# Deformable bottleneck and RBF attention: sums stored by ScalarE, loaded ahead of the residual input, a fourth slot for the second gathered tile, five pairs gathered in the front

**Trace summary.** How to read it: one execution, slowest core, us unless ns; L and a number is a source line. 1 busy time by engine, 2 the same in 40 slices (tenths; PEclk the granted TensorE clock), 3 DMA queues, 4 the chain that set the end, 5 groups by cost and what they waited for, 6 DMA issues and landing times.

```text
span 2933.5 us, 29306 instructions
## 1 busy us (share of the span) xinstructions
PE 2410.1 (82%) x10316; PEld 1960.9 (67%) x10316; DVE 1548.0 (53%) x2883; ACT 1243.5 (42%) x2429; POOL 867.7 (30%) x741
## 2 busy tenths in 40 slices
PE   7899999899577778877987787798788999987750
PEld 5787778778465667666766676576667888875640
DVE  3113115444477667767666666666666224454454
ACT  4334333333235444435444444444444224444444
POOL 0000012223334454445464655646464000000000
PEclk8999999999788889988988889899889999998875
DMA  7888889899976687768766876777686111134469
GB/s 247 250 255 232 250 245 320 293 308 318 319 271 237 218 287 262 256 216 295 256 226 237 281 243 210 273 254 237 232 284 218 63 52 44 45 117 155 155 211 393
DMA packets 320699, 679.43 MB, mean 232 GB/s; under 512 B 23272, under 2 KB 168872, under 8 KB 314152
## 3 DMA queue, kind: packets, MB, share of 16 engines
q1 hardware_dynamic: 218664, 315.03, 33.3%
q0 software_dynamic: 88064, 312.20, 31.6%
q10 hardware_dynamic: 13824, 50.34, 4.3%
HBM read 443.38 MB, written 234.09 MB: 231 GB/s over the span
## 4 chain that ended last, share of the span: by engine, by line
PE 45%; DMA 17%; DVE 13%; issue 11%; POOL 9%; ACT 5%; SPq 0%; ACTq 0%; DVEq 0%; POOLq 0%
PE bank L109 10%; PE bank L110 10%; PE bank L111 10%; POOL g L524 5%; DMA xin<-in_x 5%; PE bank L1177 4%; POOL g L528 4%; PE bank L1178 4%; PE bank L1179 4%; DVE a L826 3%; DMA acl<-acc 3%; DMA acc<-ao 2%; DMA g<-vwide,tbl 2%; DVE z L1121 2%; PE bank L1201 2%
## 5 line engine op out<-in xcount | busy, mean ns | idle before, releaser
L524 POOL DMA_INDIRECT g<-vwide,tbl x480 | 624.9, 1302 | 900.0 <-DVE a L826 530.5
L109 PE MATMUL bank<-x1h,wlh 128*128 128x512 f32 x1536 | 622.9, 406 | 42.6 <-DVE x1l L1013 42.6
L110 PE MATMUL bank<-x1l,wlh 128*128 128x512 f32 x1536 | 615.5, 401 | 0.0
L111 PE MATMUL bank<-x1h,wll 128*128 128x512 f32 x1536 | 614.6, 400 | 0.0
L547 ACT ACTIVATE g<-g,tbl 128x256 f32<-128x256 f32 x1008 | 424.8, 498 | 414.6 <-DMA g<-vwide,tbl 319.8
L826 DVE SCALAR_TENSOR_TENSOR a<-g,tbl,a 128x256 f32<-128x256 f32 x1224 | 507.8, 478 | 17.5 <-DMA g<-vwide,tbl 16.3
L109 PEld LDWEIGHTS bank<-x1h,wlh 128*128 128x128 f32 x1536 | 300.3, 195 | 112.3 <-issue 48.8
L111 PEld LDWEIGHTS bank<-x1h,wll 128*128 128x128 f32 x1536 | 298.4, 194 | 66.4
L110 PEld LDWEIGHTS bank<-x1l,wlh 128*128 128x128 f32 x1536 | 299.7, 195 | 63.6
L810 DVE TENSOR_TENSOR a<-a,g 128x1024 f32<-128x1024 f32 x196 | 239.6, 1223 | 187.1 <-ACT g L547 186.7
L1177 PE MATMUL bank<-w2h,o1h 128*128 128x512 f32 (+1 forms) x640 | 255.6, 399 | 57.5 <-ACT vb L595 57.5
(11 more groups left out here) (143 smaller groups left out, 3087.5 us busy)
## 6 DMA issues: line engine op xcount, KB each, us to landing
vwide<-vb SPq DMA_DIRECT2D x64, 1152.0 KB, 9.4
vwide<-vb SPq DMA_DIRECT2D x64, 768.0 KB, 8.6
xin<-in_x SPq DMA_DIRECT2D x64, 512.0 KB, 7.6
xf<-in_x SPq DMA_DIRECT2D x32, 1024.0 KB, 9.1
x<-xf ACTq DMA_DIRECT2D x32, 1024.0 KB, 7.5
out<-z SPq DMA_DIRECT2D x128, 256.0 KB, 4.3
xb<-x SPq DMA_DIRECT2D x38, 512.0 KB, 4.2
t<-ts ACTq DMA_DIRECT2D x64, 256.0 KB, 5.4
```

Of the source, the lines that this page charges most:

```text
L109: nc.tensor.matmul(out, wh, xh, start=first, stop=False)
L110: nc.tensor.matmul(out, wh, xl, start=False, stop=False)
L111: return nc.tensor.matmul(out, wl, xh, start=False, stop=last)
L524: pool.indirect_dma_start(slot[:].rearrange("p a c -> p (a c)"), None, d["vwide"][img], bass.IndirectOffsetOnAxis(ap=at[:, i, t, 0:1], axi ...
```

**Timings so far.**

- time, median of three runs: 2958.06 us (2945.5 to 2959.18)
- profiled execution, its own time and its span: 2935.24 us, 2933.5 us
- TensorE busy: 2410.1 us, 82% of the span
- VectorE busy: 1548.0 us, 53%
- ScalarE busy: 1243.5 us, 42%
- GpSimd busy: 867.7 us, 30%
- mean granted TensorE clock: 0.899
- moved by DMA: 679.43 MB, 232 GB/s on the mean

**Task.**

```python
# layer 0
out = relu(bn(conv1x1(x, w1)))                  # 1024 -> 256
offset = conv3x3(out, w_off, b_off)             # 18 channels
out = relu(bn(deform_conv3x3(out, offset, w2))) # 256 -> 256, 9 taps, 4 corners each
out = relu(bn(conv1x1(out, w3)) + x)            # 256 -> 1024, residual
# layer 1; n runs over all of one image
t, p, g = (einsum('oc,bchw->bohw', W, out) for W in (Wt, Wp, Wg))   # 1024 -> 512 each
att = einsum('bkn,bn->bk', [a_o * p**o for o in 0, 1, 2], g)
y = einsum('bk,bkn->bn', att, [a_o * t**o for o in 0, 1, 2])
z = einsum('oc,bchw->bohw', Wz, y)              # 512 -> 1024
out = (z - mean(z)) * rsqrt(var(z) + eps) * gn_w + gn_b + out
```

**Patch.**

- The sum of a pair was stored by GpSimd's queue, in its program behind the gathers of tap 4 of the next pair. Now ScalarE issues the store, one point (in the front two points) after the point at which VectorE folds the pair.
- The sync engine loads ACL of a chunk ahead of the two halves of the residual input XF, instead of behind them.
- From unit 66 on, the second gathered tile has four slots instead of three; it is also gathered ahead of the first.
- The front gathers 45 units (five pairs) instead of 36 (four pairs), so each pair of the loop is summed nine units earlier than before in relation to its use; five pairs are summed by VectorE alone (`ALONE`).
- For the second image five taps instead of six are stored twice (rows of 2 KB, one gather a tile); the sixth tap now takes two gathers of 1 KB rows a tile, as taps 7 to 9 did.
- In the front, one of the four input tiles of a stage is loaded and split later in the stage.

```diff
@@ -28,7 +28,7 @@
 
 
 
-WIDE = (TAPS, 6)
+WIDE = (TAPS, 5)
 
 GAMMA = 0.0001
 ALPHA2 = [(math.sqrt((2.0 * GAMMA) ** o / math.factorial(o) * math.exp(-2.0 * GAMMA))) ** 2 for o in range(3)]
@@ -49,12 +49,25 @@
     return 1 if t < WIDE[p // (PAIRS // IMGS)] else 2
 
 
-def gather_count(u):
-    return sum(gathers(v) for v in range(u % GD, u + 1, GD))
-
-
-
-ALONE = 4
+
+WIDER_FROM = 66
+
+
+def slot_of(u, i):
+    return (u - WIDER_FROM) % (GD + 1) if i and u >= WIDER_FROM else u % GD
+
+
+def slot_user(u, i):
+
+    return max((v for v in range(max(u - 2 * GD, 0), u) if slot_of(v, i) == slot_of(u, i)), default=None)
+
+
+def gather_count(u, i):
+    return sum(gathers(v) for v in range(u + 1) if slot_of(v, i) == slot_of(u, i))
+
+
+
+ALONE = 5
 
 
...
@@ -76,7 +89,7 @@
     ends, n = [], 0
     for s in range(ALLC + 2):
         for point in range(7):
-            if s == 9 and point in (4, 6) or 10 <= s <= 16 and point in (1, 3, 5, 6) or s == 17 and point < 6:
+            if s == 9 and point > 2 or 10 <= s <= 16 and point not in (0, 4) or s == 17 and point < 6:
                 n += 1
             ends.append(n)
     return ends
@@ -95,6 +108,12 @@
 
 F_ENDS = f_points()
 P_ENDS = p_points(F_ENDS[-1])
+ENDS = F_ENDS + P_ENDS
+
+
+def sums_due(k):
+
+    return [p for p in range(PAIRS) for e in [next(i for i, n in enumerate(ENDS) if n >= TAPS * p + TAPS)] if e + (2 if e < len(F_ENDS) else 1) == k]
 TAB_OPS = 22
 
...
@@ -195,6 +214,7 @@
     O2H, O2L = (m.put(n, [128, KMID, NPX], f32r, at=R5 + 32 * KB + 4 * KB * i) for i, n in enumerate(("o2h", "o2l")))
     STAGE_AT = [R5 + 68 * KB + 128, R5 + 60 * KB + 128, R5 + 64 * KB + 128]
     STAGE = [m.put(f"stage{i}", [128, 1024], at=at) for i, at in enumerate(STAGE_AT)]
+    G[1].append(m.put("g1_3", [128, 4, CMID], at=STAGE_AT[0]))
 
     WZH, WZL = m.put("wzh", [128, KIN, KCP, 128], f32r, at=R1), m.put("wzl", [128, KIN, KCP, 128], f32r, at=G_AT)
...
@@ -380,10 +400,11 @@
             for i in range(XR, 2 * XR):
                 load_x(i)
             for s in range(ALLC + 1):
-                if s < ALLC:
-                    for i in range(4 * s + 2 * XR, min(4 * s + 2 * XR + 4, 4 * ALLC)):
+                for i in range(4 * s + 2 * XR, 4 * s + 2 * XR + 3):
+                    if i < 4 * ALLC:
                         load_x(i)
                 if s == 0:
+                    load_x(2 * XR + 3)
                     pads()
                 if s == ALLC - 1:
                     for w in range(3):
@@ -393,6 +414,8 @@
                 if s:
                     for t in range(TILES):
                         store_v(s - 1, t)
+                        if t == 0 and 4 * s + 2 * XR + 3 < 4 * ALLC:
+                            load_x(4 * s + 2 * XR + 3)
                         if s == ALLC and t < 3:
                             stage(4 + t)
                 if s > 4 and s % 4 == 2:
@@ -436,10 +459,10 @@
                 if c == 0:
                     stage(12)
                 if n < ALLC:
+                    for i in range(TILES):
+                        load_acl(n, i)
                     for h in range(2):
                         load_xf(n, h)
-                    for i in range(TILES):
-                        load_acl(n, i)
                 else:
                     sp.wait_ge(fold_done, PAIRS)
...
@@ -497,9 +520,7 @@
                 at_least(pool, fold_done, p - 2)
                 pool.dma_start(TBL[p % 3][:], d["tbl"][img][:, 2 * k:2 * k + 2]).then_inc(tbl_in[p % 3], 16)
 
-            def store_acc(p):
-                pool.wait_ge(fold_done, p + 1)
-                pool.dma_start(d["acc"][p], AO[:]).then_inc(ao_out, 16)
+
 
             for u in range(UNITS):
                 p, t = divmod(u, TAPS)
@@ -515,24 +536,22 @@
                         pool.wait_ge(vb_out[b], vb_count(TILES * ALLC, b))
                 if t == 0:
                     pool.wait_ge(tbl_in[p % 3], 16 * (p // 3 + 1))
-                for i in range(2):
-                    g, slot = 2 * (u % GD) + i, G[2 * (u % GD) + i]
-                    if u >= GD:
-                        pool.wait_ge(g_used[i], u - GD + 1)
+                for i in (1, 0):
+                    g, slot = g_in[i][slot_of(u, i)], G[i][slot_of(u, i)]
+                    if u == WIDER_FROM + GD:
+                        pool.wait_ge(wl_done, 2 + GROUPS)
+                    if slot_user(u, i) is not None:
+                        pool.wait_ge(g_used[i], slot_user(u, i) + 1)
                     at = TBL[p % 3][:].bitcast(i32)
                     if gathers(u) == 1:
                         pool.indirect_dma_start(slot[:].rearrange("p a c -> p (a c)"), None, d["vwide"][img],
-                                                bass.IndirectOffsetOnAxis(ap=at[:, i, t, 0:1], axis=0)).then_inc(g_in[g], 16)
+                                                bass.IndirectOffsetOnAxis(ap=at[:, i, t, 0:1], axis=0)).then_inc(g, 16)
                     else:
                         for y in range(2):
                             pool.indirect_dma_start(slot[:, 2 * y:2 * y + 2, :].rearrange("p a c -> p (a c)"), None, d["vone"][img],
-                                                    bass.IndirectOffsetOnAxis(ap=at[:, i, t, y:y + 1], axis=0)).then_inc(g_in[g], 16)
-                if t == 4:
-                    if p:
-                        store_acc(p - 1)
-                    if p + 2 < PAIRS:
-                        load_tbl(p + 2)
-            store_acc(PAIRS - 1)
+                                                    bass.IndirectOffsetOnAxis(ap=at[:, i, t, y:y + 1], axis=0)).then_inc(g, 16)
+                if t == 4 and p + 2 < PAIRS:
+                    load_tbl(p + 2)
 
         @block.scalar
         def _(act):
@@ -540,12 +559,17 @@
                 p, t = divmod(u, TAPS)
                 if t == 0:
                     act.wait_ge(tbl_in[p % 3], 16 * (p // 3 + 1))
-                slot = G[2 * (u % GD) + 1]
-                act.wait_ge(g_in[2 * (u % GD) + 1], 16 * gather_count(u))
+                slot = G[1][slot_of(u, 1)]
+                act.wait_ge(g_in[1][slot_of(u, 1)], 16 * gather_count(u, 1))
                 for c in range(4):
                     w = corner(u, c)
                     ins = nc.scalar.activation(slot[:, c, :], slot[:, c, :], ACT.Copy, scale=TBL[p % 3][:, 1, t, w:w + 1])
                 ins.then_inc(prod_done, 1)
+
+            def store_sums(k):
+                for p in sums_due(k):
+                    act.wait_ge(fold_done, p + 1)
+                    act.dma_start(d["acc"][p], AO[:]).then_inc(ao_out, 16)
 
             def split_high(w):
...
@@ -625,18 +649,27 @@
                 if s < ALLC:
                     o1(s)
                 back, tiles = 2 <= s, 1 <= s <= ALLC
+                store_sums(7 * s)
                 if tiles:
                     v_evict(s - 1, 0)
+                if 4 * s + XR + 3 < 4 * ALLC:
+                    x_high(4 * s + XR + 3)
+                store_sums(7 * s + 1)
                 if tiles:
                     v_evict(s - 1, 1)
+                store_sums(7 * s + 2)
                 if back:
                     act.wait_ge(yp_done, s - 1)
                     at_least(act, op_done, s - 2)
                     nc.scalar.activation(Y[1][:], YP[0:OFFM, :].rearrange("p (r c) -> p r c", c=SIDE), ACT.Copy).then_inc(y_done, 1)
+                store_sums(7 * s + 3)
+                store_sums(7 * s + 4)
                 if tiles:
                     v_evict(s - 1, 2)
+                store_sums(7 * s + 5)
                 if tiles:
                     v_evict(s - 1, 3)
+                store_sums(7 * s + 6)
             for w in range(4, 6):
                 split_high(w)
 
@@ -737,6 +770,7 @@
                     if n < ALLC and q >= 6:
                         x1(n, 2 * (q - 6))
                         x1(n, 2 * (q - 6) + 1)
+                    store_sums(len(F_ENDS) + 10 * c + q)
                     p_gather(c, q)
                     if q == 0 and c:
```

More of the change, by code:

```diff
@@ L139, in program @@
     G_AT = m.region(24 * KB)
-    G = [m.put(f"g{i}", [128, 4, CMID], at=G_AT + 4 * KB * i) for i in range(2 * GD)]
+    G = [[m.put(f"g{i}_{j}", [128, 4, CMID], at=G_AT + 4 * KB * (2 * j + i)) for j in range(GD)] for i in range(2)]
     A_AT = m.region(8 * KB)
@@ L239, in program @@
     tab_chain, tab_done, tab_out = sem("tab_chain"), sem("tab_done"), sem("tab_out")
-    tbl_in, g_in, g_used = sems("tbl_in", 3), sems("g_in", 2 * GD), sems("g_used", 2)
+    tbl_in, g_in, g_used = sems("tbl_in", 3), [sems("g0_in", GD), sems("g1_in", GD + 1)], sems("g_used", 2)
     prod_done, a_done, fold_step, fold_done, ao_out = sem("prod_done"), sems("a_done", 2), sem("fold_step"), sem("fold_done"), sem("ao_out")
@@ L609, in _ @@
             for s in range(ALLC + 2):
-                if s < ALLC:
-                    for i in range(4 * s + XR, min(4 * s + XR + 4, 4 * ALLC)):
+                for i in range(4 * s + XR, 4 * s + XR + 3):
+                    if i < 4 * ALLC:
```

(13 more changed lines are left out.)

**Effect.** Run time went down by 2.3%.

The changed kernel takes 2883.9 us (median of 4 runs, 2879.92 to 2888.2), the kernel before 2956.01 us (median of four runs, 2945.5 to 2959.18) in the same comparison: a ratio of 0.9767 with a 95% interval of 0.9736 to 0.9797. That is 72.1 us less.

A forecast was written before the change was run, and what follows sets the result against it. TensorE was taken to bound the loop over chunks, its largest wait being for ACL. The terms -141.5 (ACL wait), -15 (clock), +45 (returning waits) and +12 (front) gave about -99 us, so 2859 us, range 2800 to 2925 us.

The forecast's parts named there:

- the loop was to give 111.5 us: Loop over chunks: 141.5 us of ACL wait removed, about 15 us from the clock, 45 us returning as other waits.
- the front was to lose 12 us: Front: nine more gathered units, 9 MB, at DMA share 0.89, against fewer doubled stores, add 12 us.
- TensorE's wait of 141.5 us for ACL, the loaded sums, goes: Loop over chunks: all 141.5 us that TensorE waits for the loads of ACL, in 22 waits, are removed.
- 45 us of the gain return as waits for o2l and x1l: Loop: VectorE must deliver o2l and x1l, already waited for 81.4 and 42.6 us; 45 us return there.
- more gathers in the second image: Loop, second image: more gathers, in shorter chunks, partly relieved by the fourth slot; no separate size, within the returning 45 us.
- Its rival, in which the gathers pace the loop: Loop: whole wait moves to o2l and x1l, front loses 30 us; about 2990 us; slower had chance 0.06.
- the clock gives about 15 us in the loop: Loop: granted clock 0.91, against 1.00 where TensorE never stops, rises a little with less idle time, worth about 15 us.

**Why the prediction was right and where it was wrong.**

The direction and the size of the total were right: 2859 us was forecast in a range of 2800 to 2925 us, and 2883.9 us was measured, 72 us less than before against 99 us less forecast. But the sum reached it by the wrong terms, and that it came near is luck, as two errors partly cancelled: the loop was to give 111.5 us (141.5 + 15 - 45) and gave none, the front was to lose 12 us and gave 72.4 us.

**The main cause of the measured outcome** is a part that the prediction did not price at all: in the front one of a stage's four input tiles is loaded and split later. That part alone in the old kernel gave 2887.06 us against 2942.21 us (ratio 0.9818, 0.9771 to 0.9866; the whole change 0.9767, 0.9736 to 0.9797). The changed kernel without that part took 1.0024 times the time of before (1.0004 to 1.0045).

How it works is seen in ScalarE's timeline of one stage. Before:

```profile
276.73 1.06 ACT L571 ACTIVATE xh<-xin 128x1024 fp32r<-128x1024 f32 x1 [1.66 <-PE bank L111]
283.24 1.06 ACT L571 ACTIVATE xh<-xin 128x1024 fp32r<-128x1024 f32 x1 [5.45 <-DMA xin<-in_x]
284.21 1.43 ACT L581 ACTIVATE o1f<-bank,bi,sc 128x512 f32<-128x512 f32 x2
```

and in the changed kernel:

```profile
242.94 1.06 ACT L595 ACTIVATE xh<-xin 128x1024 fp32r<-128x1024 f32 x1 [1.66 <-PE bank L130]
245.61 1.45 ACT L605 ACTIVATE o1f<-bank,bi,sc 128x512 f32<-128x512 f32 x2 [1.60 <-PE bank L130]
```

The fourth split (`xh<-xin`, of an input tile) waited 5.45 us for its tile to land (36.9 us in 6 waits between 100 and 400 us), and relu (`o1f`) and the evictions stood behind it in ScalarE's program. So they came late, and TensorE waited for evicted banks. With the fourth split behind the first evictions that wait is gone, the stage falls from 47 to 49 us to 41.0 us, and the granted clock between 100 and 400 us goes from 0.93 to 1.00. Of 1.2 and 2.4 GHz this is the upper level without a break, where short waits had cost part of the time at the lower. The Trainium skill (TensorE: Matmul & The Clock Gate, Part 1: The HAM clock gate) says that "the default state is throttled, and activity releases the throttle"; the trace agrees, with 298.27 of 300 us busy at 1.00 against 279.29 us at 0.93.

Both halves of that part, the later load and the later split, are needed. With only the split moved the kernel took 0.999 times the time of before, with only the load moved 1.0006 times. With the split late and the load early, the sync engine's queue waits at the load for a slot (107.5 us between 100 and 400 us, against 61.3 us with both moved) and holds up the stores behind it; from 450 to 650 us TensorE then waited 21.3 us for evictions, against 1.6 us with both moved. The Trainium skill (DMA: Bandwidth & Descriptors, Anatomy of one DMA — SWDGE (gpsimd) path) says that a semaphore wait of a DMA happens on the issuing sequencer before dispatch; these waits of the queue show it.

Point by point:

- That TensorE's wait of 141.5 us for ACL, the loaded sums, goes: right, 5.0 us are left. But it was counted as gained, and the loop did not get shorter: 1584.6 us instead of 1567.7 us from its first to its last projection, a difference no larger than that between profiles with the same loop (1567.7, 1577.8, 1579.6 and 1584.4 us in four kernels whose loop is that of before).
- That 45 us of the gain return as waits for o2l and x1l, which VectorE delivers: this is one step that failed, by its size: those two went from 124.0 to 300.9 us, so 177 us came, not 45. In the first image much of the gain was kept (chunks of 98.5 us became 89 to 91 us); in the second, chunks grew from 100 to 105 us to 107 to 112 us. Both causes there were part of the change: with six instead of five taps of the second image stored twice the changed kernel took 2844.66 us (ratio to before 0.9673 instead of 0.9767, loop 1537.1 us instead of 1584.6 us), and with the first tile of a unit gathered ahead of the second 2840.85 us (0.9664, loop 1546.8 us). VectorE reads the first tile itself, and had to wait for it when it came second (173.3 us from 1320 to 2100 us, about 10 us in the old order). The prediction named "more gathers in the second image", but neither priced their issue on GpSimd, 1.25 us each, nor looked at the order. Its rival, in which the gathers pace the loop, is in part what happened there. Their number and their order each cost time, but GpSimd still waited 208.4 us for free slots from 1320 to 2100 us, so it was not busy throughout.
- That the clock gives about 15 us in the loop: wrong. The loop's clock stayed at 0.91 in the first image and fell from 0.90 to 0.87 in the second. The clock's gain came in the front.
- That the front loses 12 us: wrong, and this step failed most. The front was 72.4 us shorter with nine more gathered units (one tap of a pair each) in it; the later fourth input tile was left out of the sum. The nine units, less the doubled stores of one tap, cost next to nothing there: with the fourth tile put back the loop began at 833.5 us, against 837.0 us before, at a DMA share of 0.91 from 450 to 650 us. The doubled stores alone have a price: with six taps of the second image stored twice the loop of the changed kernel began at 776.5 us instead of 764.6 us.

What stays open: how much the store of the sums by ScalarE, the order of the loads, the fourth slot and the fifth pair bring by themselves (none was taken out alone), what the time would be with six doubled taps and the first tile first together, and what keeps the second image's chunks above 100 us when either is undone (101 to 105 us and 103 to 108 us).

**What to carry to other kernels.**

In a program that an engine runs in order, an instruction that waits for a transfer delays all that stands behind it, also work whose data are ready; look at what stands behind the wait, not at the few us of the wait. Where a buffer's consumer moves later, its load has to move with it in the queue, or the queue stands at it and holds up others.
Before the largest wait of TensorE is counted as a gain, ask which wait is next by the same engine chain: here 136.5 us of one went and 177 us of two others came.
And price every part of a change, also one that looks like a detail beside the others.

**What the runs showed of the hardware that was not expected.**

- Short waits went with a loss of about as much again through TensorE's clock: with 20.7 us of waits in 300 us the granted clock was 0.93 and a matmul took 217 ns of busy time; with 8.2 us of waits (the split alone moved) it was 0.95 and 211 ns; without waits it was 1.00 and 200 ns.
- The front's DMA went from a share of 0.87 and 246 GB/s (100 to 400 us) to 0.98 and 290 GB/s, and to 344 GB/s in the second image's stages, without a wait of TensorE's for it between 100 and 400 us: the 0.87 to 0.93 of before was not its limit.
- A gather of half a tile occupies GpSimd as long as one of a whole tile: 0.94 to 0.95 us at best and 0.30 us to the next, and 1.24 us on the mean for both (240 of half a tile, 144 of a whole one, from 1300 to 2100 us in the changed kernel).
